# Engine loops that carry twelve sequences in one pass instead of four, in a token tower of 128 sequences

**Profile.** The page is one execution under the profiler, slowest core; times in us unless marked ns, Lnnn a source line. Parts: engine busy times, 40 slices in busy tenths (PEclk is TensorE's granted clock), DMA queues, the critical chain, the costliest instruction groups (busy, mean ns, idle before and its releaser), DMA issues.

```text
span 13032.7 us, 279503 instructions
## 1 busy us (share of the span) xinstructions
PE 10719.6 (82%) x65702; PEld 7942.2 (61%) x66850; DVE 10247.5 (79%) x48800; ACT 9979.8 (77%) x25732; POOL 8593.0 (66%) x8324
## 2 busy tenths in 40 slices
PE   3888888888888888888888888888888888888887
PEld 2666666666666666666666666666666666666665
DVE  4887887788888887887787777788778788887775
ACT  3777777777777777777777777777777777777776
POOL 3666666666666666666666666666666666666665
PEclk9898888899988998898889888899899899989988
DMA  4222232222222222322222222222222222222222
GB/s 61 65 59 60 59 64 57 58 62 64 58 59 65 60 58 60 64 59 58 59 64 58 58 58 65 59 58 60 64 58 59 63 62 58 59 65 59 58 59 49
DMA packets 397896, 783.76 MB, mean 60 GB/s; under 512 B 170544, under 2 KB 205488, under 8 KB 395952
## 3 DMA queue, kind: packets, MB, share of 16 engines
q0 software_dynamic: 268288, 547.36, 20.1%
q1 hardware_dynamic: 127920, 217.36, 7.8%
HBM read 558.59 MB, written 4.19 MB: 43 GB/s over the span
## 4 chain that ended last, share of the span: by engine, by line
PE 56%; DVE 16%; ACT 11%; issue 10%; DVEq 4%; ACTq 2%; SPq 1%; POOL 0%; DMA 0%; another core or an unknown queue 0%; POOLq 0%
PE bank L1095 19%; PE bank L1065 9%; PE bank L1057 6%; ACT short L767 5%; PE bank L1061 4%; DVEq L1111 4%; DVE top_i L1192 3%; DVE picked L1190 3%; PE bank L911 2%; ACT kv L801 2%; DVE top_s L1196 2%; ACTq L592 2%; PE bank L955 2%; DVE top_s L1186 2%; PE bank L1031 1%
## 5 line engine op out<-in xcount | busy, mean ns | idle before, releaser
L554 POOL DMA_INDIRECT kv<-memory_table,rows x8192 | 8455.8, 1032 | 4166.4 <-issue 2471.7
L1095 PEld LDWEIGHTS bank<-table,wgt 128*128 128x128 f32 x32768 | 4415.0, 199 | 505.3 <-issue 68.0
L1095 PE MATMUL bank<-table,wgt 128*128 128x128 f32 x32768 | 4519.4, 283 | 0.0
L781 ACT ACTIVATE wgt<-bank 128x512 f32<-128x512 f32 x4096 | 2425.2, 592 | 1576.2 <-PE bank L1065 1565.5
L767 ACT ACTIVATE short<-bank,short_col 128x512 bf16<-128x512 f32 x4096 | 2789.5, 681 | 4.3 <-remote 4.3
L801 ACT ACTIVATE kv<-kv,weight 128x128 f32<-128x128 f32 x8192 | 2524.1, 397 | 2.6 <-DMA kv<-memory_table,rows 2.6
L1065 PE MATMUL bank<-short,push_down 128*128 128x512 bf16 x4093 | 1619.2, 396 | 625.9 <-ACT short L767 472.2
L1057 PE MATMUL bank<-tiles,pick_stair 128*128 128x512 bf16 x3968 | 1584.1, 399 | 0.9 <-ACT short L767 0.9
L1061 PE MATMUL bank<-tiles,pick_keys 128*128 128x512 bf16 x3079 | 1244.0, 404 | 304.4 <-ACT wgt L781 247.7
L1065 PEld LDWEIGHTS bank<-short,push_down 128*128 128x128 bf16 x4096 | 401.1, 98 | 1533.0 <-issue 1511.5
L1456 DVE TENSOR_TENSOR kv<-kv 128x1024 f32<-128x1024 f32 (+2 forms) x1536 | 1193.3, 777 | 34.7 <-ACT kv L801 2.6
(11 more groups left out here) (277 smaller groups left out, 17570.0 us busy)
## 6 DMA issues: line engine op xcount, KB each, us to landing
kv<-memory_table,rows POOLq DMA_INDIRECT x8192
tiles<-tiles SPq DMA_DIRECT2D x384, 256.0 KB
tiles<-tiles SPq DMA_DIRECT2D x256, 192.0 KB
tiles<-tiles SPq DMA_DIRECT2D x256, 128.0 KB
tiles<-tiles SPq DMA_DIRECT2D x256, 64.0 KB
table<-memory_table SPq DMA_DIRECT2D x32, 256.0 KB, 16.3
out<-h SPq DMA_DIRECT2D x128, 32.0 KB
feat<-feature_table,feat_idx POOLq DMA_INDIRECT x128, 3.3
```

Source lines behind the costliest of these rows:

```text
L554: pool.indirect_dma_start(kv[:, h, t, :], None, memory_table, bass.IndirectOffsetOnAxis(rows[k][:, h, t:t + 1], 0)).then_inc(kv_landed[h], 16)
L781: nc.scalar.activation(wgt[u % 2][:, :, :].rearrange("p h t -> p (h t)"), ps_s[:, :], ACT.Exp).then_inc(wgt_ready, 1)
L1095: ins = mm(ps_acc[:, h * T:(h + 1) * T], wgt[u % 2][:, h, :], table[:, h, unit_of(u)[3], :], start=(u == 0 and h == 0), stop=(u == UNITS - ...
```

**Old kernel.**

| | before |
|---|---|
| time, median of 3 | 13029.54 us (13021.07 to 13033.06) |
| profiled execution, its own time | 13034.83 us |
| its span, first to last instruction | 13032.7 us |
| mean granted TensorE clock | 0.897 of full speed |
| TensorE (PE) busy | 10719.6 us, 82% |
| VectorE (DVE) busy | 10247.5 us, 79% |
| ScalarE (ACT) busy | 9979.8 us, 77% |
| GpSimd (POOL) busy | 8593.0 us, 66% |
| chain that ended last | PE 56%, DVE 16%, ACT 11%, issue 10%, DVEq 4% |

**Task.**

```python
h = tok(x, ...)                                    # embedding rows, small products, layer norm
h = h + mixer(layernorm(h), ...)                   # convolution and state-space scan
h = h + memory_ffn(layernorm(h), ...)              # below
h = h + attention(layernorm(h), ...)
h = h + experts(layernorm(h), ...)                 # router, 2 of 6 experts

def memory_ffn(x, ...):                            # 8 heads, 64*64 rows of memory for each
    sim = jnp.einsum('pbnhd,pkhd->pbnhk', q, pk_keys)
    scores, idx = jax.lax.top_k(sim, PK_TOPK)      # 16 of 64 on each of two sides
    ...
    final_scores, pk_idx = jax.lax.top_k(score, FINAL_TOPK)
    final_scores = jax.nn.softmax(final_scores, axis=-1)
    ...
    k = jnp.einsum('bnhk,bnhkd->bnhd', kv_scores, keys_table[ind])
    v = jnp.einsum('bnhk,bnhkd->bnhd', kv_scores, values_table[ind])
    ...                                            # causal attention with these k and v
```

**Modification.** The loop of TensorE, VectorE, ScalarE and SyncE gets a body of twelve rounds and is passed 10 times. To make the count come out, eight rounds instead of four are written out ahead of it; three stay behind it. 131 rounds are run in both kernels, in the same order, with the same interleaving in each. GpSimd's loop keeps its four sequences in a pass.

```diff
-LOOP = 4
+LOOP = 12
+EARLY = 6
+POOL_LOOP = 4
...
-            for n in range(-2, 2):
+            for n in range(-2, EARLY):
                 one_round(n)
-            if SEQS > 4:
-                with eng.Fori(0, (SEQS - 4) // LOOP) as i:
-                    at = [eng.snap(i * LOOP + 2 + c) for c in range(LOOP + 3)]
-                    turns = [eng.snap(i * (LOOP // 2) + 1 + c) for c in range(LOOP // 2 + 2)]
-                    for first in range(LOOP):
-                        one_round(None, (at[first:], [(turns[(first + a + 1) // 2], (first + a + 1) % 2) for a in range(4)]))
+            with eng.Fori(0, (SEQS - 2 - EARLY) // LOOP) as i:
+                at = [eng.snap(i * LOOP + EARLY + c) for c in range(LOOP + 3)]
+                turns = [eng.snap(i * (LOOP // 2) + EARLY // 2 + c) for c in range(LOOP // 2 + 2)]
+                for first in range(LOOP):
+                    one_round(None, (at[first:], [(turns[(first + a + 1) // 2], (first + a + 1) % 2) for a in range(4)]))
             for n in range(SEQS - 2, SEQS + 1):
                 one_round(n)
...
-                with pool.Fori(0, (SEQS - 4) // LOOP) as i:
-                    at = [pool.snap(i * LOOP + 3 + c) for c in range(LOOP)]
-                    for c in range(LOOP):
+                with pool.Fori(0, (SEQS - 4) // POOL_LOOP) as i:
+                    at = [pool.snap(i * POOL_LOOP + 3 + c) for c in range(POOL_LOOP)]
+                    for c in range(POOL_LOOP):
                         gather_rows(at[c], c % 2)
```

**After the run.** New time over old: 0.9951, so close to no change.

| | before | after |
|---|---|---|
| time, median of 5 | 13029.54 us (13008.47 to 13033.06) | 12963.30 us (12956.76 to 12969.81) |
| ratio, 95% interval | | 0.9951 [0.9937, 0.9965] |
| span of the profiled execution | 13032.7 us | 12956.4 us |
| mean granted TensorE clock | 0.897 | 0.904 |

A forecast was written before the change was run, and what follows sets the result against it. Time was taken as the sum of rounds of TensorE, VectorE and ScalarE, plus seams between passes. Removing 21 passes at 6.0 to 9.0 us gives 126 to 189 us; 140 taken, 12,890 us, range 12,830 to 12,975 us.

The forecast's parts named there:

- All engines pay the stall at the same moment, about 3 us for a jump: At the seam where the loop starts its next pass, all engines stall together and nothing hides it: about 3 us.
- A jump costs 6.0 us net, by the rounds of one pass: First two rounds of a pass, 107.5 + 97.0, against two undisturbed rounds, 198.5: 6.0 us lost for one seam.
- The other reading: The round holding the seam against the mean of the pass's other three, 98.5: it loses 9.0 us.
- the forecast of 140: Gain in us from taking away 21 of 31 passes, taken near the lower end of 126 to 189.
- The passes that are left cost what they did: At the loop's remaining seams: the change takes away 21 of 31 passes and adds nothing the prediction saw.
- Rounds, and the fetched instructions for them, cost the same in a longer body: Inside the longer loop body: the rounds, and the instructions fetched for them, stay as many, so nothing is added.
- the way to a slower kernel: Eighty rounds far from a seam run about 3 us longer: 240 lost, 126 saved, 13,140 us; slower given 0.03.
- The gain if the stall alone went, 60 us,: At the removed seams only the stall goes and the low clock stays: about 60 us, to 12,970 us.

**Why the forecast had the sign right, and twice the gain.**

The cause of the gain is the jump back of TensorE's own loop. At each of them the step from the last product of `dense` to the first product of the next round's `after` (L920) took 3.53 us in the kernel before, against 0.37 us at a seam without a jump, and the change left nine of 30 jumps. With the longer loop on TensorE alone, the other engines still passing through theirs 31 times, the kernel took 12,971.3 us against 13,025.7 us, 54 us faster where the whole change gave 66. With sixty rounds in a pass and one jump left it took 12,894.7 us.

- *All engines pay the stall at the same moment, about 3 us for a jump.* Right in size, wrong in the engines. The step is 3.53 - 0.37 = 3.2 us longer on the mean of 30 jumps. The work did not resume with L920, as the prediction read it: eight small products stand ahead of that, and TensorE was idle for 2.97 us. It is TensorE's own wait for instructions: with the longer loop on TensorE alone it stood at its own nine jumps and at no other seam. In the trace of before, 3.8 us pass from its branch to its first instruction of the new pass; one 16 KB packet of instructions starts 1.05 us after the branch and takes 1.1 us, on the mean. The Trainium skill, Runtime: NRT & Kernel Launch, section "Instruction fetch mechanics", says that a taken branch whose target is not in the window forces a fetch before execution goes on; the packet and the stall at every jump agree. VectorE and ScalarE have such gaps too, 3.5 and 2.7 us, but TensorE does not wait for them.
- *A jump costs 6.0 us net, by the rounds of one pass.* This is the step that failed: the term was read from a dear pass. Its round with the jump took 107.5 us, as eleven of the 30 such rounds did (107.4 to 108.3); the others took 100.3 to 103.4, and the mean is 103.93. The net price was 4.34 us, so 21 jumps were worth 91 us and not 126. The other reading, the first round alone against the other three, gave 9.0 us in that pass and gives 5.4 us on the mean; the forecast of 140 leans towards it. The part mis-sized is what follows the stall, the lower clock: 6.0 - 3.2 = 2.8 us in that pass, 1.2 us on the mean of the 30. With nearly the same stall the rounds with a jump took 100.4 us at a granted clock of 0.93, 102.7 at 0.88 and 107.9 at 0.83, by groups. Over the kernels measured here what follows the stall lay between -0.4 and 1.2 us on the mean of a kernel, so it is no fixed price of a jump.
- *The passes that are left cost what they did.* This failed as well. In the changed kernel the step takes 5.41 us at each of its nine jumps, and a jump costs 6.04 us net: 9 x 1.70 = 15 us given back. The reason is where the branch stands in TensorE's program. There the fetch of the block that lies straight ahead starts mostly 0.6 to 0.7 us after the branch, beside that of the jump's target; the target's packet then takes 1.9 us and lands 3.1 us after the branch instead of 2.2, and 5.1 us pass from branch to first instruction. TensorE is idle for 4.45 us instead of 2.97, and the eight products behind that take 1.03 us instead of 0.63. The later landing is 0.9 us of this; not all of the rest is explained. A shift of 64 instructions ahead of the loop brought the step to 3.39 us with the same body of twelve rounds; a shift of 32 in the kernel before, with its body of four, brought it to 5.28 us and made that kernel 39 us slower. The length of the body does not matter to it, nor the place where the loop starts: with four rounds in a pass and the start of the changed kernel it was 3.63 us. Three of the seven kernels measured have the branch at that place, counted modulo 256 instructions, and took 5.15 to 5.41 us; the four others took 3.33 to 3.63.
- *Rounds, and the fetched instructions for them, cost the same in a longer body.* Right for the rounds: those away from a jump take 98.82 us before and 98.81 us after, and 98.70 us with sixty in a pass, so the way to a slower kernel, that rounds far from a pause sink to a lower clock, did not happen. The sum by the trace is 91 - 15 = 76 us, the difference of the two spans; 66 us is that of the medians.
- *The gain if the stall alone went, 60 us,* was close to the measured 66 partly by luck: it leaves out two terms of opposite sign. What follows the stall gives back some 27 us too (30 x 1.2 less 9 x 1.0), and the longer stall at the nine jumps takes 17 us away (9 x 1.9).

Left open: in the changed kernel shifted by 64 instructions the shorter stall did not show in the time (12,959.1 us against 12,963.3), since the waits that made the shift took 7 us and its ordinary rounds were some 0.2 us longer. What sets the clock, in the round behind a stall and in ordinary rounds, from one program or occasion to the next was not tried.

**What to carry to other kernels.**

The hardware loop of the engine that set the time paid a wait for instructions at each jump back: 3.2 us of stall on TensorE in the kernel before, and 2.6 to 6.0 us net over the kernels measured. The number of jumps times that is what a longer body can return. When a price is read from one pass of a loop, read several passes, or the mean over all: here the dearest and the cheapest were 8 us apart in rounds of 100. And where a change moves code, look at the instruction queue's packets beside the branch: a second one there went with a stall of 5.2 to 5.4 us instead of 3.3 to 3.6, and 32 or 64 instructions more ahead of the loop switched between the two.

**What the runs showed of the hardware.**

- Thirty-two instructions that run once, ahead of a loop, slowed the kernel by 39 us (1.0024 [1.0014, 1.0034]): they moved the branch to a place where the next block's fetch starts just behind it, and the stall at its 30 jumps grew by 1.75 us on the mean. A jump's net price grew by 1.3 us.
- TensorE's instructions come in 16 KB packets on a queue of their own (q8), one for about 256 instructions (594 for 151,914 with sixty rounds in a pass). At a jump the target was fetched anew every time, in every kernel, also where the block straight ahead was just being fetched.
- The round with a jump took between 100.3 and 108.3 us in one execution of the kernel before, in three groups that go with the granted clock in it (0.93, 0.88 and 0.83), with the same work and nearly the same stall.
